# A Mamba block and its feed-forward: VectorE's first phase without a loop, chunk 0's skip behind chunk 1's mask, silu(z) and its product at new places

## The chip, the cores and the metric

The kernel runs on one core of a Trainium2 chip. The metric is the time of one execution in device microseconds (us). The engines work side by side and are held in step by semaphores alone: TensorE (PE, matmuls, with its weight loads as PEld), VectorE (DVE), ScalarE (ACT), GpSimd (POOL), and SyncE (SP), which here only issues DMAs.

## The reference

Input x has 2 sequences of 4096 tokens with 512 features, all in fp32. The first half is a Mamba2 layer on the normalised x:

```
zxbcdt = layernorm(x) @ in_proj_w.T
z, xBC, dt_raw = split(zxbcdt)                     # 1024, 1280, 16 columns
xBC = silu(conv_b + causal convolution of xBC, 4 taps)
x, B, C = split(xBC);  dt = softplus(dt_raw + dt_bias);  a = dt * -exp(A_log)
per chunk of 128 tokens and head of 64:
  y  = (C @ B.T * exp(cumsum differences) * causal * dt) @ x     # inside the chunk
  y += C @ state * exp(cumsum);  state = state * decay + (dt * decay_end * B).T @ x
y = (y + x * D) * silu(z);  y = y * rsqrt(mean(y*y) + eps) * norm_w
x = x + y @ out_proj_w.T
```

`x * D` is the skip. The second half is a feed-forward with ternary weights and a low-rank addition: h = xn @ w_fc + gate * (xn @ v.T @ fast_b.T @ u.T), then x + relu(h)^2 @ w_proj.

## The kernel before

The program has two phases, one behind the other. **Phase one** computes y with its skip and stores y and z to DRAM. **Phase two** loads both, forms y * silu(z), projects and runs the feed-forward. In both a unit is 256 tokens of one sequence, in two chunks of 128; there are 32 units (`UNITS`). Each engine has its own program, written out by hand in `step(u)`: a step finishes unit u and prepares unit n = u + 1 (projections, convolution, normalisation of the unit behind that). The order of the calls in `step` is the order of the engine's queue, and a wait holds up all that is queued behind it.

`over_units` (L88) runs `step` over the units: units 0 and 1 are written out, units 2 to 29 are the body of a hardware loop of 14 passes with two units each, units 30 and 31 are written out again. All five engines use it in both phases, each with a loop of its own.

The pieces that matter, in phase one: on DVE `mask_cb` (L881) begins a unit's step; `scale_inputs` (L892, L895) scales x by dt; `convolve` (L863) does three taps of the next unit's convolution, in five pieces; `mask(u, c, g)` (L904) multiplies half a chunk's decay matrix in `e_buf` by the masked C.B; `from_state` (L913) writes y from the state; `add_intra` (L936) adds the matmuls inside the chunk; `finish(u, c)` (L941) adds the skip `xd`, of 128 x 1024, to y and signals `y_ready`; `normalise` (L799) and `xn_low` (L807) prepare the unit after next; `decay_state` (L921) scales the state. On ACT `silu_x` (L672) takes the convolved parts, and `decay_exp` (L701, L705) makes the exponentials of `e_buf`; chunk 1's four exponentials stand behind the last `silu_x`, interleaved with z's copies and the softplus.

`y_ready` has two users. SP stores the chunk's y (L299) and then, in the same queue, spreads the next unit's row sums: a small store (L311), and, when that has landed, two loads that broadcast them into `e_buf` (L317). POOL computes the skip product `xd = x * D` (L372) for the next chunk, since there is one `xd` buffer.

In phase two: ACT's `open_gate` (L1504) waits for z and makes silu(z) in place; DVE's `gate_y` (L1547) waits for that and for y, and multiplies; PE transposes the result (`transpose_y`, L1399) at the start of the next step. `squared_relu` (L1512, L1516), `x_high` (L1496), `x_low` (L1603), `split_low_rank` (L1613 to L1618, which makes `zl`) and `output` (L1635, L1638) are the neighbours on ACT and DVE; PE's `down` (L1450) is the last projection. SP loads y and z of the unit after next (L1341, L1343), z when `gate_y` of the unit before has freed its buffer.

Of the kernel before, what the change touches and what calls it, by code (L numbers as in the profile page):

```python
# [41 lines left out]
UNITS = BATCH * SEQ // TOK  # L42
# [40 lines left out]
def wait(eng, signal, unit, k):  # L83

    value = unit.n * signal.per_unit + k
    if isinstance(value, int) and value <= 0:
        return
    eng.wait_ge(signal.sem, value)  # L88


def over_units(eng, step):

    for b in range(2):
        step(Unit(0, b))
    with eng.Fori(1, ITERS - 1) as it:
        for b in range(2):
            step(Unit(it, b))
    for b in range(2):
        step(Unit(ITERS - 1, b))


def mm3(pe, out, parts_l, parts_r, first=True, last=True):
# [27 lines left out]
def phase1(nc, x, w_in, conv_w, conv_b, dt_bias, a_log, d_skip, ident_d, tri_d, acs_d, yg, zg):  # L130
    with ExitStack() as ctx:
# [156 lines left out]
        with nc.Block() as block:  # L288
# [482 lines left out]
            def _(dve):  # L771
# [126 lines left out]
                def mask(u, c, g):  # L898

                    wait(dve, e_ready, u, c * NQ + 2 * g + 2)  # L900
                    if g == 0:
                        wait(dve, cbm_ready, u, c + 1)
                    e = e_buf[:, c, 2 * g:2 * g + 2].rearrange("p q h i -> p (q h) i")
                    dve.tensor_tensor(e, e, cbm[:, c:c + 1, :].to_broadcast([P, 2 * QUAD, P]), ALU.mult  # L904
                                      ).then_inc(s_ready.sem, 1)
# [26 lines left out]
                def add_intra(u, c, g):  # L932
                    wait(dve, intra_ps, u, c * NQ + 2 * g + 2)
                    wait(dve, y_off, u, G2 * c + g + 1)
                    s = y[:, c, g * 512:(g + 1) * 512]
                    dve.tensor_tensor(s, ps_i[:, :], s, ALU.add).then_inc(y_intra.sem, 1)  # L936

                def finish(u, c):
                    wait(dve, xd_ready, u, c + 1)
                    wait(dve, y_intra, u, G2 * c + 2)  # L940
                    dve.tensor_tensor(y[:, c, :], y[:, c, :], xd[:, :], ALU.add).then_inc(y_ready.sem, 1)  # L941

                def step(u):
                    n = u.ahead(1)
                    more = n.exists()

                    def next_conv(i):
                        if more:
                            convolve(n, i)

                    mask_cb(u, 0)
                    scale_inputs(u, 0)
                    next_conv(0)
                    mask(u, 0, 0)
                    next_conv(1)
                    from_state(u, 0, 0)
                    next_conv(2)
                    from_state(u, 0, 1)
                    decay_state(u, 0)
                    mask(u, 0, 1)  # L960
                    add_intra(u, 0, 0)
                    next_conv(3)
                    add_state(u, 0, 0)
                    if more:
                        dt_bias(n)
                    next_conv(4)
                    if more:
                        keep_history(n)
                    add_state(u, 0, 1)
                    add_intra(u, 0, 1)  # L970
                    mask_cb(u, 1)
                    scale_inputs(u, 1)
                    if more:
                        dt_first(n)
                    if more:
                        statistics(n.ahead(1))
                    mask(u, 1, 0)
                    if more:
                        dt_second(n)
                    finish(u, 0)  # L980
                    from_state(u, 1, 0)
                    from_state(u, 1, 1)
                    if more:
                        normalise(n.ahead(1))
                    mask(u, 1, 1)
                    add_intra(u, 1, 0)
                    if more:
                        cum_copy(n)
                        xn_low(n.ahead(1), 0)
                    decay_state(u, 1)  # L990
                    add_state(u, 1, 0)
                    if more:
                        xn_low(n.ahead(1), 1)
                    add_intra(u, 1, 1)
                    add_state(u, 1, 1)
                    finish(u, 1)
# [42 lines left out]
                for c in range(CH):  # L1039
                    xn_low(u0.ahead(1), c)  # L1040
                cum_copy(u0)
                over_units(dve, step)


def phase2(nc, x, yg, zg, norm_w, w_out, w_fc, w_proj, u_t, v_lr, fast_bt, gate, ident_d, out):
    with ExitStack() as ctx:
# [60 lines left out]
        def flat(t):  # L1107
            return t.rearrange("p a b -> p (a b)")
# [223 lines left out]
        with nc.Block() as block:  # L1332
# [151 lines left out]
            @block.scalar  # L1484
            def _(act):
                def y_high(u, i):
                    wait(act, yT_ps, u, i + 1)

                    wait(act, o_ps, u.back(1), CH)
                    act.activation(flat(yT_hi[:, 2 * i:2 * i + 2, :]), ps_t[i % 2][:, :], ACT.Copy  # L1490
                                   ).then_inc(yT_hi_ready.sem, 1)

                def x_high(u, c):
                    wait(act, xT_ps, u, c + 1)
                    wait(act, up_ps, u.back(1), MF // 2)
                    act.activation(xnT_hi[:, :, c * P:(c + 1) * P],  # L1496
                                   ps_t[c][:, :].rearrange("p (k t) -> p k t", k=KD),
                                   ACT.Copy).then_inc(xT_hi_ready.sem, 1)

                def open_gate(u):  # L1500
                    if not u.exists():
                        return
                    act.wait_ge(z_loaded[u.b].sem, (u.it + 1) * 16)
                    act.activation(z_in[:, :, :], z_in[:, :, :], ACT.Silu).then_inc(z_open.sem, 1)  # L1504

                def squared_relu(u, i):
                    wait(act, up_ps, u, i + 1)

                    wait(act, r_lo_ready, u, i - 1)
                    for j in range(2):  # L1510
                        m = 2 * i + j
                        ins = act.activation(r[:, i % 2, j, :], ps_u[i % 2][:, j * TOK:(j + 1) * TOK],  # L1512
                                             ACT.Relu, scale=sfc[:, m:m + 1])
                    ins.then_inc(relu_done.sem, 1)
                    wait(act, relu_done, u, i + 1)
                    act.activation(r[:, i % 2], r[:, i % 2], ACT.Square).then_inc(sq_ready.sem, 1)  # L1516

                def step(u):
                    n = u.ahead(1)
                    more = n.exists()  # L1520
                    for i in range(MF // 2):
                        if more and i % 2 == 0:
                            y_high(n, i // 2)
                        squared_relu(u, i)
                    if more:
                        for c in range(CH):
                            x_high(n, c)
                    open_gate(n.ahead(1))

                u0 = Unit(0, 0)  # L1530
                open_gate(u0)
                for i in range(4):
                    y_high(u0, i)
                for c in range(CH):
                    x_high(u0, c)
                open_gate(u0.ahead(1))
                over_units(act, step)

            @block.vector
            def _(dve):  # L1540
# [90 lines left out]
                def output(u, c):  # L1631
                    wait(dve, down_ps, u, c + 1)

                    wait(dve, stored[c], u, 0)
                    dve.tensor_tensor(o_buf[:, c, :], ps_d[c][:, :], so[:, :], ALU.mult  # L1635
                                      ).then_inc(scaled.sem, 1)
                    wait(dve, scaled, u, c + 1)
                    dve.tensor_tensor(o_buf[:, c, :], o_buf[:, c, :], x1[:, u.b, c, :], ALU.add  # L1638
                                      ).then_inc(out_ready.sem, 1)

                def step(u):
                    n = u.ahead(1)
                    more = n.exists()
                    for i in range(MF // 2):
                        if more and i % 2 == 0:
                            y_low(n, i // 2)
                        split_squares(u, i)
                    if more:
                        mean_square(n)
                        for c in range(CH):  # L1650
                            residual(n, c)
                        normalise(n)
                    output(u, 0)
                    if more:
                        for c in range(CH):
                            x_low(n, c)
                        split_low_rank(n)
                    gate_y(n.ahead(1))
                    output(u, 1)

                def ternary_proj(k):
# [75 lines left out]
```

## Time and profile before

| | |
|---|---|
| median of 3 runs | 3107.32 us (3107.01 to 3108.23) |
| profiled execution | 3106.6 us, its span 3104.8 us |
| busy, share of the span | PE 95%, weight loads 80%, DVE 72%, ACT 56%, POOL 8% |
| mean granted clock of PE | 0.985 |
| phase one / two | to about 1488 us / from there |

Times in the rows are counted from the span's start. A share of busy time is a mean over two phases with different limits. "Idle before" is the time for which an engine had nothing to run, and the arrow behind it names what ended that; "issue" means that nothing in the profile did. The granted clock is given as a share of 2.4 GHz.

### The profile page before, as it was taken

What the parts mean: (1) busy time and instruction counts of PE and PEld (TensorE: products, weight loads), DVE (VectorE), ACT (ScalarE), POOL (GpSimd) and SP (SyncE); (2) the same over time, 40 slices, a digit from 0 to 9 for tenths busy, and PEclk for the clock granted to TensorE, in tenths of its full rate; (3) what the DMA queues carried; (4) which work ended last, traced back from release to release, by engine and by line L of the source; (5) the groups of instructions that cost most, each with busy time, mean ns of one, the idle gap of its engine ahead of it and who ended that gap; (6) DMA issues with size and microseconds to landing.
All of it is one profiled execution on the core that took longest, in us unless ns stands there. A gap on an engine that the chain in (4) does not pass through costs nothing.

```text
span 3104.8 us, 58344 instructions
## 1 busy us (share of the span) xinstructions
PE 2958.3 (95%) x20956; PEld 2497.8 (80%) x20956; DVE 2221.2 (72%) x4141; ACT 1724.7 (56%) x3518; POOL 240.6 (8%) x260
## 2 busy tenths in 40 slices
PE   8999999999999999998579999999999999999999
PEld 7887777777777877776368888888888888888888
DVE  6999889889988988998665555555555555555554
ACT  5787777878787787878523233333342333333423
POOL 0110110111011011101000000000000000000000
PEclk8999999999999999999879999999999999999999
DMA  3223312322331332233422122121121221221210
GB/s 125 97 95 116 123 70 114 123 110 81 116 123 69 115 123 110 80 116 109 166 82 82 45 78 81 44 78 58 63 81 44 78 81 44 78 81 41 81 54 14
DMA packets 82324, 269.07 MB, mean 87 GB/s; under 512 B 10624, under 2 KB 12032, under 8 KB 73488
## 3 DMA queue, kind: packets, MB, share of 16 engines
q1 hardware_dynamic: 82208, 267.85, 23.2%
q8 instruction: 33, 0.54, 0.1%
q14 instruction: 83, 0.68, 0.1%
HBM read 183.42 MB, written 84.41 MB: 86 GB/s over the span
## 4 chain that ended last, share of the span: by engine, by line
PE 45%; DVE 4%; issue 1%; DMA 0%; ACT 0%; DVEq 0%; POOL 0%; SPq 0%
PE q L1450 12%; PE q L109 12%; PE q L1439 8%; PE q L1438 8%; DVE y_in L1547 2%; PE q L1399 2%; PE q L1440 2%; PE q L1418 1%; PE q L119 1%; PE q L118 1%; DVE zl L1615 0%; DVE zl L1618 0%; DMA z_in<-gate_in_dram 0%; DVE zl L1613 0%; ACT z_in L1504 0%
## 5 line engine op out<-in xcount | busy, mean ns | idle before, releaser
L1438 PE MATMUL q<-x2T_hi,fc 128*128 128x256 f32 x2048 | 518.8, 286 | 0.0
L1439 PE MATMUL q<-x2T_lo,fc 128*128 128x256 f32 x2048 | 508.2, 281 | 0.0
L1450 PE MATMUL q<-proj,r_hi 128*128 128x512 f32 x1024 | 406.8, 397 | 0.0
L1450 PE MATMUL q<-proj,r_lo 128*128 128x512 f32 x1024 | 404.7, 395 | 0.0
L863 DVE SCALAR_TENSOR_TENSOR acc<-raw,cw,acc 128x256 f32<-128x256 f32 x960 | 392.9, 477 | 3.0 <-ACT acc L663 3.0
L109 PE MATMUL ps_x<-xnT_hi,w_hi 128*128 128x256 f32 x1280 | 388.5, 303 | 1.5 <-DVE xnT_lo L807 1.5
L1438 PEld LDWEIGHTS q<-x2T_hi,fc 128*128 128x128 f32 x2048 | 388.8, 190 | 0.0
L1439 PEld LDWEIGHTS q<-x2T_lo,fc 128*128 128x128 f32 x2048 | 388.4, 190 | 0.0
L701 ACT ACTIVATE e_buf<-e_buf,cum 128x128 f32<-128x128 f32 x1024 | 325.5, 393 | 64.7 <-DMA e_buf<-acs_dram 64.7
L109 PE MATMUL ps_x<-xnT_lo,w_hi 128*128 128x256 f32 x1280 | 360.9, 282 | 0.0
L109 PE MATMUL ps_x<-xnT_hi,w_lo 128*128 128x256 f32 x1280 | 360.9, 282 | 0.0
L1496 ACT ACTIVATE x2T_hi<-q 128x512 fp32r<-128x512 f32 x64 | 34.9, 597 | 565.1 <-PE q L1418 565.1
L1512 ACT ACTIVATE r<-q,sfc 128x256 f32<-128x256 f32 x512 | 214.7, 471 | 196.0 <-PE q L1440 194.4
L1625 DVE CAST r_hi<-r 128x512 fp32r<-128x512 f32 x256 | 109.5, 428 | 273.1 <-ACT r L1516 273.1
L109 PEld LDWEIGHTS ps_x<-xnT_hi,w_hi 128*128 128x128 f32 x1280 | 242.8, 190 | 17.1 <-issue 17.1
L109 PEld LDWEIGHTS ps_x<-xnT_lo,w_hi 128*128 128x128 f32 x1280 | 242.8, 190 | 15.4 <-issue 15.4
L109 PEld LDWEIGHTS ps_x<-xnT_hi,w_lo 128*128 128x128 f32 x1280 | 243.0, 190 | 0.0
L1450 PEld LDWEIGHTS q<-proj,r_lo 128*128 128x128 f32 x1024 | 192.2, 188 | 44.3
L1450 PEld LDWEIGHTS q<-proj,r_hi 128*128 128x128 f32 x1024 | 192.1, 188 | 43.6
L109 PE MATMUL ps_x<-w_hi,xnT_hi 128*128 128x512 f32 x512 | 222.7, 435 | 0.0
L109 PE MATMUL q<-wo_hi,yT_hi 128*128 128x512 f32 x512 | 203.6, 398 | 1.4 <-DVE yT_lo L1572 1.4
L109 PE MATMUL q<-wo_hi,yT_lo 128*128 128x512 f32 x512 | 203.3, 397 | 0.0
(188 smaller groups left out, 6225.5 us busy)
## 6 DMA issues: line engine op xcount, KB each, us to landing
e_buf<-acs_dram SPq DMA_DIRECT2D x64, 1024.0 KB, 5.6
gate_in_dram<-zs SPq DMA_DIRECT2D x32, 1024.0 KB, 8.0
gated_dram<-y SPq DMA_DIRECT2D x64, 512.0 KB, 3.2
y_in<-gated_dram SPq DMA_DIRECT2D x32, 1024.0 KB, 5.7
z_in<-gate_in_dram SPq DMA_DIRECT2D x32, 1024.0 KB, 7.7
x_in<-x_dram SPq DMA_DIRECT2D x32, 512.0 KB, 5.8
x<-x_dram SPq DMA_DIRECT2D x32, 512.0 KB, 3.6
out_dram<-o_buf SPq DMA_DIRECT2D x64, 256.0 KB, 2.1
```

The source lines that it names most:

```text
L109: ins = pe.matmul(out, parts_l[a][k], parts_r[b][k], start=first and k == 0 and j == 0, stop=last and k == n - 1 and j == 2)
L701: ins = act.activation(e_buf[:, c, q, h, :], e_buf[:, c, q, h, :], ACT.Relu, bias=cum[:, u.b, 0, c, head:head + 1], scale=-1.0)
L863: dve.scalar_tensor_tensor(acc[:, m, :], raw[:, m, tap:tap + TOK], cw[:, m, tap:tap + 1], acc[:, m, :], ALU.mult, ALU.add).then_inc(conv_s ...
L1399: ins = pe.transpose(ps_t[i % 2][:, o:o + P], y_in[:, u.b, c, (2 * i + m) * P:(2 * i + m + 1) * P], ident[:, :])
L1438: pe.matmul(dst, w, xnT_hi[:, k, :], start=(k == 0), stop=False)
L1439: pe.matmul(dst, w, xnT_lo[:, k, :], start=False, stop=False)
L1440: ins = pe.matmul(dst, lr_u[:, m * P:(m + 1) * P], zl[:, :], start=False, stop=True)
L1450: ins = pe.matmul(ps_d[c][:, :], t[:, f, c * P:(c + 1) * P], proj[:, f, :], start=(f == 0 and t is r_hi), stop=(f == MF - 1 and t is r_lo))
L1496: act.activation(xnT_hi[:, :, c * P:(c + 1) * P], ps_t[c][:, :].rearrange("p (k t) -> p k t", k=KD), ACT.Copy).then_inc(xT_hi_ready.sem, 1)
L1512: ins = act.activation(r[:, i % 2, j, :], ps_u[i % 2][:, j * TOK:(j + 1) * TOK], ACT.Relu, scale=sfc[:, m:m + 1])
L1547: dve.tensor_tensor(y_in[:, u.b, c, :], y_in[:, u.b, c, :], z_in[:, c, :], ALU.mult).then_inc(y_gated.sem, 1)
L1625: dve.tensor_copy(r_hi[:, 2 * i:2 * i + 2, :], r[:, i % 2]).then_inc(r_hi_ready.sem, 1)
```

## The change

```diff
+def every_unit(step):
+    for n in range(UNITS):
+        step(Unit(n // 2, n % 2))
...
 # phase one, VectorE's step(u)
                     if more:
                         dt_second(n)
-                    finish(u, 0)
                     from_state(u, 1, 0)
                     from_state(u, 1, 1)
                     if more:
                         normalise(n.ahead(1))
                     mask(u, 1, 1)
+                    finish(u, 0)
                     add_intra(u, 1, 0)
...
                 cum_copy(u0)
-                over_units(dve, step)
+                every_unit(step)
...
 # phase two, ScalarE's step(u)
                         squared_relu(u, i)
+                    open_gate(n.ahead(1))
                     if more:
                         for c in range(CH):
                             x_high(n, c)
-                    open_gate(n.ahead(1))
...
 # phase two, VectorE's step(u)
                         normalise(n)
+                    gate_y(n.ahead(1))
                     output(u, 0)
                     if more:
                         for c in range(CH):
                             x_low(n, c)
                         split_low_rank(n)
-                    gate_y(n.ahead(1))
                     output(u, 1)
```

In phase one DVE's program is written out for all 32 units, with no loop; the other engines keep theirs. In each of its steps chunk 0's skip moves from ahead of `from_state` of chunk 1 to behind the mask of chunk 1's second half. In phase two silu(z) of the unit after next moves ahead of `x_high`, and its product moves ahead of `output(u, 0)`. No computation is added or removed.

## Rows read from the trace of the kernel before

**Rows 1.** Waits of all engines: who for whom, us in total, times, longest.

```profile
DVE cbm L881 <- issue: 60.9, 13, 5.2
...
DVE e_buf L904 <- ACT e_buf L705: 40.7, 34, 2.7
...
ACT e_buf L701 <- DMA e_buf<-acs_dram: 64.7, 32, 4.2
```

**Rows 2.** Windows of two units: length, then busy us by engine as headed.

```profile
core 0: us, PE busy (x) PEld busy (x) DVE busy (x) ACT busy (x) POOL busy (x), PEclk, DMA share, GB/s
109.23:196.39 87.16, 86.19 (x723) 70.45 (x722) 82.84 (x156) 71.04 (x156) 12.16 (x8) 1.00 0.29 110
697.86:788.27 90.41, 86.31 (x721) 70.23 (x720) 81.46 (x154) 70.98 (x156) 11.07 (x8) 1.00 0.28 105
```

**Rows 3.** DVE's timeline, first instruction of units 2 and 30: start, us.

```profile
152.78 0.28 DVE L881 TENSOR_TENSOR cbm<-ps_y,tri 128x128 f32<-128x128 f32 x1
...
1417.82 0.28 DVE L881 TENSOR_TENSOR cbm<-ps_y,tri 128x128 f32<-128x128 f32 x1
```

**Rows 4.** Line L892 alone: ns min/median/max, first and last start.

```profile
L892 DVE TENSOR_TENSOR xdt<-x_tok,dt x64: 1211/1218/2953, 64.3 to 1475.3; 128x1024 f32<-128x1024 f32 x64
```

**Rows 5.** DVE's timeline in one unit of phase one.

```profile
726.91 1.22 DVE L941 TENSOR_TENSOR y<-y,xd 128x1024 f32<-128x1024 f32 x1
...
732.00 1.22 DVE L904 TENSOR_TENSOR e_buf<-e_buf,cbm 128x1024 f32<-128x1024 f32 x1 [1.15 <-ACT e_buf L705]
733.15 0.68 DVE L936 TENSOR_TENSOR y<-ps_i,y 128x512 f32<-128x512 f32 x1
...
735.00 1.22 DVE L921 TENSOR_TENSOR state<-state,ecum 128x1024 f32<-128x1024 f32 x1
```

**Rows 6.** ACT's timeline in the same unit, the last part of the convolved input.

```profile
718.83 0.63 ACT L672 ACTIVATE bcT<-acc 128x512 f32<-128x512 f32 x1 [0.85 <-DVE acc L863]
```

**Rows 7.** Timeline of POOL and SP in the same unit.

```profile
728.21 1.90 POOL L372 TENSOR_TENSOR xd<-x_tok,d_b 128x1024 f32<-128x1024 f32 x1 [1.24 <-DVE y L941]
...
734.35 0.34 SPq L311 DMA_DIRECT2D acs_dram<-acs_row  x1
```

**Rows 8.** DMA issues: times, KB each, median us to landing.

```profile
gated_dram<-y SPq DMA_DIRECT2D x64, 512.0 KB, 3.2
...
z_in<-gate_in_dram SPq DMA_DIRECT2D x32, 1024.0 KB, 7.7
...
acs_dram<-acs_row SPq DMA_DIRECT2D x32, 16.0 KB, 1.4
```

**Rows 9.** PE's waits in phase two from 1630 us on.

```profile
PE q L1399 <- DVE y_in L1547: 16.3, 30, 0.6
```

**Rows 10.** DVE's timeline in one unit of phase two.

```profile
2299.18 0.69 DVE L1635 TENSOR_TENSOR o_buf<-q,so 128x512 f32<-128x512 f32 x1 [3.15 <-PE q L1450]
...
2306.41 2.36 DVE L1547 TENSOR_TENSOR y_in<-y_in,z_in 128x1024 f32<-128x1024 f32 x2
```

**Rows 11.** PE's timeline at the end of that unit and early in the next.

```profile
2307.69 0.40 PE L1450 MATMUL q<-proj,r_hi 128*128 128x512 f32 x1
2307.93 0.39 PE L1450 MATMUL q<-proj,r_lo 128*128 128x512 f32 x1
2308.83 0.66 PE L1399 MATMUL q<-ident,y_in 128*128 128x128 f32 x4 [0.51 <-DVE y_in L1547]
...
2313.60 0.60 PE L1399 MATMUL q<-ident,y_in 128*128 128x128 f32 x4
```

**Rows 12.** ACT's and SP's timeline there and in the next unit.

```profile
2299.52 1.09 ACT L1496 ACTIVATE x2T_hi<-q 128x512 fp32r<-128x512 f32 x2 [17.60 <-PE q L1418]
2300.49 1.92 ACT L1504 ACTIVATE z_in<-z_in 128x2048 f32<-128x2048 f32 x1
...
2312.11 0.37 SPq L1343 DMA_DIRECT2D z_in<-gate_in_dram  x1
...
2328.79 0.63 ACT L1516 ACTIVATE r<-r 128x512 f32<-128x512 f32 x1
```

**Rows 13.** A window of phase one with the lower granted clock (columns as in rows 2).

```profile
435.30:438.70 3.40, 3.40 (x11) 2.37 (x12) 3.40 (x8) 2.18 (x4) 0.00 (x0) 0.50 0.00 0
```

## The prediction, made before the change was run

> **What bounds the kernel now.** I read the waits first, then windows that lay two equal stretches side by side, then each phase's timeline by engine. The waits name one idle time that no work explains: VectorE (DVE) stood still 60.9 us in 13 pieces in front of the first instruction of its unit, `mask_cb` (L881), until "issue", so nothing in the profile released it [rows 1]. Phase one's loop has 14 passes, two units each (2 to 29), and so 13 jumps back.
>
> The windows price a jump. Two units of straight code (109.23 to 196.39) take 87.16 us, 43.58 each; two units with a jump (697.86 to 788.27) take 90.41 us, with TensorE (PE) busy equally long, 86.19 and 86.31 us [rows 2]. Unit 2 starts at 152.78 and unit 30 at 1417.82 [rows 3]: 28 units in 1265.0 us, where 28 x 43.58 is 1220.2. The 13 jumps cost 44.8 us. That is less than 60.9, since the unit behind a jump is shorter. A part of the shortening has a row: `scale_inputs` (L892) takes 2.95 us at most and 1.21 at least [rows 4]; the long ones stand beside the product `xd` of GpSimd (POOL), which behind a jump is over before DVE goes on.
>
> What sets 43.58 in a straight unit? DVE waits at L904, the mask of chunk 1's second half, 1.15 us for ScalarE's (ACT's) exponential [rows 5]; the waits count 34 of these, 40.7 us [rows 1]. ACT entered that stretch at 718.83, released by DVE's last convolution (L863) after 0.85 us [rows 6], and its timeline has no gap from there until it releases the mask at 732.00: 13.2 us. Behind the mask DVE has no wait until the next unit's last convolution; PE hangs on DVE there too, since its program waits for `add_intra` (L936) and `xn_low` (L807) before it goes on to the next unit's projections. So the unit is a ring: ACT's 13.2 us, the mask, DVE's work behind it (beside it PE's, through `xn_low`), and back to ACT. DVE's work during ACT's 13.2 us is covered, with 1.15 us to spare; **what stands behind the mask is paid in full.**
>
> In phase two PE is the bound. It stops once per unit, at the transposes of the next gated y (L1399), for the product with silu(z) on DVE (L1547): 30 stops, 16.3 us [rows 9].
>
> **Part 1, the loop.** 13 jumps go, with their 44.8 us. No engine instruction is added; the loop's 28 units stand in the program one behind the other. That straight code runs at 43.58 has been seen: units 1 and 2 run ahead of any jump [rows 2]. PE, ACT, POOL and SP keep their loops. Late next, where DVE isn't: ACT's first exponential waits for the broadcast rows of `e_buf` in every unit, 32 times, 64.7 us [rows 1], so 2 us of each of ACT's jumps are covered. Bounds: 38 us, if 0.5 us per pass of other engines' jumps come to light (44.8 - 13 x 0.5), to 46. The row's 60.9 is excluded, because the shorter unit goes with the jump. I take -44.
>
> **Part 2, chunk 0's skip behind the mask.** `finish(u, 0)` (L941, 1.22 us, at 726.91) lies inside ACT's 13.2 us and costs nothing there [rows 5]. Taken out, DVE reaches the mask earlier and waits about 2.3 us instead of 1.15; the mask still starts at 732.00. Behind it, an instruction of 1.22 us lets the next one start after 1.15, as the mask itself does (732.00 to 733.15) [rows 5]. So `add_intra` (L936), `xn_low` and all that follows come 1.15 us later, and PE waits for both. No cover is left: 31 unit starts lie behind such a mask, 31 x 1.15 = **+35.6 us**. (In the last unit the order alone changes.)
>
> What the step releases moves too. SP's store of chunk 0's y waits for it, and in SP's order it stands ahead of the small store of the row sums (L311, now issued at 734.35 [rows 7]), on which the loads of `e_buf` hang. The y store would issue at 734.4 and land 3.2 us later, at 737.6; the row sums would issue 1.15 later than now, at 735.5, and land by themselves 1.4 us later, at 736.9 [rows 8]. Bounds: 0.7 us per unit if the small store must end behind the large one, 0 if not. I take 0: of the 34 waits at L904 [rows 1] 32 are those of the second mask of chunk 1, so a unit's first exponentials, which hang on `e_buf`, come in time for DVE today in all but two cases; by what margin no row tells.
>
> POOL is moved past the mask as well: `xd` of chunk 1 waits for the skip (now 728.21, for 1.90 us [rows 7]). It would run from 734.45, 0.08 behind the skip's end as now, to 736.35. Beside it stand `add_intra`, the copies of the sums and `xn_low`, which read PSUM, and then `decay_state` (L921), from 736.15 instead of 735.00 [rows 5]. Upper bound: the 1.74 us by which L892 is stretched under a whole overlap [rows 4]; lower bound 0. The overlap here is 0.2 us, so I take 0.07: 31 x 0.07 = +2.
>
> The Trainium skill, "SBUF — State Buffer", section "Who interferes with whom", says that a VectorE instruction with two SBUF inputs and a GpSimd instruction that reads SBUF exclude each other, the later one waiting for the earlier to end. By it `decay_state` waits for the last 0.2 us of `xd` and not more; were they to start together, the sum would be 31 x 1.74 = 54 us worse.
>
> **Part 3, phase two.** The silu of the next z (`open_gate`, 1.92 us) now stands behind the last square (to 2329.42) and ahead of `x_high`, where ACT idles 17.60 us [rows 12]; it is covered. It waits for z, issued at 2312.11 [rows 12] and landing 7.7 us later [rows 8], at 2319.8: ready. Queued behind it on ACT is `x_high` alone, some 15 us later.
>
> The product (`gate_y`, L1547, 2.36 us) moves from behind `split_low_rank` to the place ahead of `output(u, 0)`, where DVE waits 3.15 us for PE (L1635, at 2299.18) [rows 10]. It would run from 2296.0 to 2298.4, and `output` still starts at 2299.18. Queued behind it are `output`, `x_low` and `split_low_rank`, on which PE's next unit hangs; without the 3.15 us they would be 2.36 us late. The y of that unit is issued on SP just ahead of its z, so it has landed too. PE's transposes then find y gated some 10 us ahead. Late next there is `zl`, complete when the product starts now, at 2306.41 [rows 10]; PE needs it behind the transposes, at 2308.6. No stop is left.
>
> The gain: the last `down` matmuls start at 2307.69 and 2307.93, 0.24 apart, so the transposes could start at 2308.17 instead of 2308.83 [rows 11]: 0.66 us. The four take 0.66 us after a stop and 0.60 without one [rows 11], so 0.72 for this unit, whose printed idle time is 0.51. The mean idle time of the 30 is 16.3 / 30 = 0.54, 0.03 to 0.04 more: about 0.76 each. 30 x 0.76 = **-23 us**. Bounds: 16.3 if only the printed idle time returns, 24.
>
> **The sum.** -44 + 35.6 + 2 - 23 = -29.4 us. The profiled execution took 3106.6 us (span 3104.8 and 1.8 around it), 0.7 below the median of 3107.32, so **3078 us** from the median. With the bounds at one side: -46 + 35.6 - 24 = -34.4 (3073); at the other, the 0.7 at a third of its size: -38 + 35.6 + 2 + 31 x 0.23 - 16.3 = -9.6 (3098).
>
> **Rivals.** (A) The skip is free behind the mask too. That needs slack in ACT's 13.2 us or in DVE's run behind the mask. Against it: in every unit DVE waits at that mask for ACT, never ACT for the mask's place. 3107.3 - 44 - 23 = 3040.
>
> (B) What DVE's jumps hid comes to light: with one engine straight, the jumps of the other four set the pace, and half of part 1 is lost: 3078 + 22 = 3100. For it: four loops stay. Against it: PE and ACT show no wait of several us until "issue" at a jump.
>
> (C) Slower than before, by PE's clock. The moved skip adds a pause of over 1 us per unit to PE in front of L514, between transposes and small matmuls. In this trace the granted clock once stood at 0.50 (1.2 GHz) for the 3.40 us from 435.30 [rows 13]. If each unit got such a stretch and PE lost half of it, 31 x 1.7 = 53 us: 3131. It decides from 29.4 / 31 = 0.95 us per unit on. Against it: the two units with a jump of the second window show 1.00 [rows 2], though PE idles 4.1 us in them.
>
> The Trainium skill, "TensorE: Matmul & The Clock Gate", section "HAM oscillation — how this bites in real kernels", says that matmuls in bursts with pauses between them fall back to half clock again and again. That is rival C; the trace bears it out in one stretch and not in the windows [rows 2].
>
> **How the numbers follow.** Forecast 0.68, A 0.12, B 0.12, C 0.08. The forecast and B hold 0.80: the range goes up to 3102 for B, and down to 3058, half way to A, for a skip that costs half of its 35.6. A measurement of this kernel tells about 0.2%, 6.2 us, from no change. Faster than 3101.1: forecast, A and a little over half of B, less the forecast's upper tail, 0.82; the same 0.10; slower 0.08.
>
> **What would show it.** Right: no idle time until "issue" at L881; the wait at chunk 1's second mask up from 1.15 to 2.3 us or more; unit starts of phase one about 44.8 us apart, all alike; a PE wait of about 1 us for L936 in each unit; no PE stop at L1399 from phase two's second unit on. Wrong: units of 43.6 us (A), longer and shorter units in turn (B), stretches of clock 0.50 in phase one (C), or an `output(u, 0)` that starts behind the product instead of behind PE.

## The result and the profile after

| | before | after |
|---|---|---|
| median of 4 runs | 3107.78 us (3107.01 to 3110.16) | 3088.77 us (3085.11 to 3091.08) |
| ratio | | 0.9936 (0.9919 to 0.9954) |
| profiled execution, its span | 3106.6, 3104.8 us | 3085.1, 3083.3 us |
| mean granted clock of PE | 0.985 | 0.983 |

19.0 us were gained where 29.4 were forecast: inside the range, 10.8 us later than the predicted time. Line numbers are higher by 6 than in the kernel before (L881 is now L887, L904 is L910, L1399 is L1405).

The waits of all engines in the changed kernel, as in [rows 1]:

```profile
DVE e_buf L910 <- ACT e_buf L711: 96.4, 37, 3.8
...
ACT e_buf L707 <- DMA e_buf<-acs_dram: 71.7, 32, 4.4
...
PE ps_i L520 <- DVE y L942: 30.8, 31, 1.7
...
PE q L1405 <- DVE y_in L1553: 21.1, 2, 16.9
```

The 60.9 us until "issue" ahead of `mask_cb` are gone. The wait at the mask went from 40.7 to 96.4 us. PE stops 31 times at L520 for `add_intra`, a mean of 0.99 us, where it hardly stopped before. The 30 stops at the transposes of phase two [rows 9] are gone; the two that are left are those of its first units.

DVE's timeline around that mask in one unit, and PE's at the same place:

```profile
685.00 1.23 DVE L910 TENSOR_TENSOR e_buf<-e_buf,cbm 128x1024 f32<-128x1024 f32 x1 [2.90 <-ACT e_buf L711]
686.14 1.22 DVE L947 TENSOR_TENSOR y<-y,xd 128x1024 f32<-128x1024 f32 x1
687.28 0.68 DVE L942 TENSOR_TENSOR y<-ps_i,y 128x512 f32<-128x512 f32 x1
...
689.12 1.30 DVE L927 TENSOR_TENSOR state<-state,ecum 128x1024 f32<-128x1024 f32 x1
```

```profile
688.02 0.69 PE L520 MATMUL ps_i<-xdt,e_buf 128*64 128x64 f32 x16 [0.94 <-DVE y L942]
689.35 0.63 PE L409 MATMUL ps_t<-ident,xn 128*128 128x128 f32 x4 [0.65 <-DVE xnT_lo L813]
```

The skip stands behind the mask and moves `add_intra` 1.14 us back (686.14 to 687.28). `decay_state` (L927) takes 1.30 instead of 1.22 us, beside POOL's product. PE now stops twice in a row, for 0.94 and 0.65 us.

The first instruction of units 2 and 30 (as [rows 3]), then windows of two units and of 3.4 us (columns as in [rows 2]):

```profile
153.87 0.28 DVE L887 TENSOR_TENSOR cbm<-ps_y,tri 128x128 f32<-128x128 f32 x1
...
1416.46 0.28 DVE L887 TENSOR_TENSOR cbm<-ps_y,tri 128x128 f32<-128x128 f32 x1
```

```profile
739.00:828.70 89.70, 86.44 (x722) 70.50 (x721) 81.91 (x155) 71.13 (x156) 11.00 (x8) 1.00 0.28 106
873.60:965.00 91.40, 87.92 (x722) 72.01 (x721) 82.12 (x155) 71.46 (x156) 10.19 (x8) 0.98 0.27 105
914.70:918.10 3.40, 3.40 (x29) 3.28 (x27) 3.30 (x6) 1.74 (x4) 0.00 (x0) 0.50 0.64 265
```

Most units last 44.78 to 44.94 us (half of 89.70 is 44.85); the forecast had 44.80. But 28 units took 1416.46 - 153.87 = 1262.6 us, and 28 x 44.80 is 1254.4: **8.2 us too many**. Four units lasted 46.3 us, 1.47 more than the rest, and one 45.5. Just ahead of each of the four the granted clock stood at 0.50 (1.2 GHz) for 3.4 us: from 419.7, 914.7, 1095.6 and 1276.5. The second window holds one of these stretches, and the third is the stretch itself. What PE did before it fell:

```profile
913.98 0.63 PE L409 MATMUL ps_t<-ident,xn 128*128 128x128 f32 x4 [0.65 <-DVE xnT_lo L813]
914.53 1.03 PE L520 MATMUL ps_i<-xdt,e_buf 128*64 128x64 f32 x16
915.49 1.97 PE L467 MATMUL ps_x<-ident,acc 128*128 128x128 f32 x8
```

The small matmuls of L520 that took 0.69 us above take 1.03 here, and the transposes of L467 1.97 instead of 1.09. All four stretches begin 0.7 to 0.9 us behind the end of the second of PE's two stops. 4 x 1.47 + 0.7 for the one unit of 45.5 make 6.6 of the 8.2 us. From the profiled execution before, the forecast is 3106.6 - 29.4 = 3077.2, and this one took 7.9 us more: 7.4 in units 2 to 29 (the sum had taken -44 where 44.8 stood) and 0.8 in phase two; 1.4 us were won ahead of unit 2 and some 0.9 lost behind unit 30. The other three executions had mean clocks of 0.980 to 0.982 and took 3 to 6 us more.

In phase two, DVE (the product and the next `output`) and PE's last `down` with the transposes behind it:

```profile
2332.82 2.35 DVE L1553 TENSOR_TENSOR y_in<-y_in,z_in 128x1024 f32<-128x1024 f32 x2
2336.16 0.69 DVE L1641 TENSOR_TENSOR o_buf<-q,so 128x512 f32<-128x512 f32 x1 [0.98 <-PE q L1456]
```

```profile
2298.12 0.40 PE L1456 MATMUL q<-proj,r_lo 128*128 128x512 f32 x1
2298.35 0.60 PE L1405 MATMUL q<-ident,y_in 128*128 128x128 f32 x4
```

`output(u, 0)` still waits for PE, 0.98 us, so the product is hidden. The transposes start 0.23 us behind the last `down`, without a stop. A unit of phase two takes 46.80 us instead of 47.54: 30 x 0.74 = 22 us.

### The profile page after: what moved, and what is told of

It reads as the page before. It is cut to its first block and busy times, and to the rows that moved or that the text cites. A ratio compares the mean times of both kernels' runs of the same rounds, so it can differ in the third digit from the quotient of the medians.

```text
span 3083.3 us, 57153 instructions
## 1 busy us (share of the span) xinstructions
PE 2956.6 (96%) x20956; PEld 2506.2 (81%) x20956; DVE 2222.9 (72%) x4141; ACT 1722.4 (56%) x3518; POOL 236.4 (8%) x260
## 5 line engine op out<-in xcount | busy, mean ns | idle before, releaser
L1456 PEld LDWEIGHTS q<-proj,r_hi 128*128 128x128 f32 x1024 | 192.1, 188 | 43.8
L910 DVE TENSOR_TENSOR e_buf<-e_buf,cbm 128x1024 f32<-128x1024 f32 x128 | 155.3, 1213 | 96.5 <-ACT e_buf L711 96.4
L1496 ACT ACTIVATE yT_hi<-q 128x512 fp32r<-128x512 f32 x128 | 74.9, 585 | 258.8 <-PE q L1405 258.8
```

Source lines behind the costliest of these rows:

```text
L1456: ins = pe.matmul(ps_d[c][:, :], t[:, f, c * P:(c + 1) * P], proj[:, f, :], start=(f == 0 and t is r_hi), stop=(f == MF - 1 and t is r_lo))
```

## The experiments

The theory after this comparison: each step of the sum held, and what is missing is the clock. The skip's new pause of PE brings stretches of 0.50, which the sum priced at zero. The rival: the missing us lie in what the skip released late, the rows of `e_buf` behind the store of y, or POOL's product.

| run | change | us | ratio to before | less than before | unit, us | longest stop of PE in a usual unit, us | stretches of 0.50, 100 to 1400 us |
|---|---|---|---|---|---|---|---|
| after | all three parts | 3088.77 | 0.9936 (0.9919 to 0.9954) | 19.0 | 44.85 | 0.99 | 4 |
| e9_after_again | the same | 3091.75 | 0.9948 (0.9934 to 0.9961) | 17.5 | 44.9 | 1.03 | 6 |
| e1_unroll | part 1 | 3062.54 | 0.9858 (0.9843 to 0.9873) | 43.8 | 43.63 | 0.53 | 0 |
| e2_skip | part 2 | 3156.61 | 1.0166 (1.0152 to 1.018) | -50.3 | 43.2, 50.2 | 1.30 | 17 |
| e3_phase2 | part 3 | 3085.86 | 0.9928 (0.9915 to 0.9942) | 20.5 | as before | as before | 3 |
| e4_no_skip | parts 1 and 3 | 3040.08 | 0.9786 (0.9773 to 0.98) | 66.3 | 43.62 | 0.53 | 0 |
| e5_fill | after, pause filled | 3083.55 | 0.9929 (0.9915 to 0.9942) | 22.5 | 44.97 | 0.64 | 1 |
| e6_double | after, pause doubled | 3148.59 | 1.0136 (1.012 to 1.0151) | -42.6 | 45.92, 47.4 | 2.07 | 22 |
| e10_spare | e4, work behind `xn_low` | 3073.26 | 0.9889 (0.9874 to 0.9904) | 36.0 | 44.66 | 0.64 | 0 |
| e8_late_skip | e4, chunk 1's skip later | 3065.43 | 0.9869 (0.9854 to 0.9884) | 40.6 | 44.4 | 1.02 | 0 |

"Less than before" goes by the kernel before as timed beside each set (3107.78, 3106.34, 3106.02 and 3109.26 us). The stop is the mean of the row at which PE stops longest in each unit; e5_fill has two of 0.64. In the changed kernel, e2_skip, e5_fill and e6_double a second stop, of 0.65 us at L409, follows 0.7 us behind the first. The kernel before has 2 stretches there.

**The parts one by one.** Part 1 alone:

```diff
-                over_units(dve, step)
+                every_unit(step)
```

> Part 1 alone: VectorE's phase one without a loop, the skip and phase two as before. The theory (the jumps cost what the windows of before showed, and nothing that they hid comes to light): units of 43.6 us all alike, no idle time until "issue" ahead of mask_cb, 3107.8 - 44 = 3063 us (3059 to 3069). Rival, the other four engines' jumps show: longer and shorter units in turn, half of it lost, 3085 us.

3062.54 us, 43.8 less. The theory's units and the theory's time; the other engines' loops bring nothing to light. DVE's first instruction of units 2 and 30 there, 28 x 43.64 us apart:

```profile
153.02 0.28 DVE L887 TENSOR_TENSOR cbm<-ps_y,tri 128x128 f32<-128x128 f32 x1
...
1374.88 0.29 DVE L887 TENSOR_TENSOR cbm<-ps_y,tri 128x128 f32<-128x128 f32 x1
```

Part 2 alone, with the loop kept:

```diff
-                    finish(u, 0)
                     from_state(u, 1, 0)
...
                     mask(u, 1, 1)
+                    finish(u, 0)
```

> Part 2 alone: chunk 0's skip behind the mask of chunk 1's second half, with VectorE's loop kept. The theory (what stands behind the mask is paid in full): 31 x 1.2 = 37 us more, 3145 us, and in the changed kernel's manner some further us wherever the granted clock drops to 0.50 beside the new PE pause: 3145 to 3155. Rival, the jumps' slack swallows the skip in every second unit: 3107.8 + 19 = 3127 us.

3156.61 us, 50.3 more, 13 over the 37 that were put down for the length. The granted clock shows 17 stretches of 0.50, where the kernel before has 2. What one of them costs beside a jump can't be read off here: the passes of two units take 92.2 to 95.0 us, and those without a stretch are not the short ones. PE's waits and the clock from 100 to 1400 us:

```profile
PE ps_i L520 <- DVE y L942: 36.5, 28, 1.9
PE ps_t L409 <- DVE xnT_lo L813: 18.0, 28, 0.7
PE ps_y L505 <- DVE y L919: 13.8, 11, 1.8
```

```profile
100.00:1400.00 1300.00, 1229.60 (x10024) 1004.59 (x10024) 1125.20 (x2142) 993.40 (x2168) 150.35 (x110) 0.98 0.27 103
```

Here a pass has the stop at L520 and the jump's stops (L505) too. The time lies just above the range that was written down for it.

Part 3 alone:

```diff
+                    open_gate(n.ahead(1))
                     if more:
                         for c in range(CH):
                             x_high(n, c)
-                    open_gate(n.ahead(1))
...
+                    gate_y(n.ahead(1))
                     output(u, 0)
...
-                    gate_y(n.ahead(1))
                     output(u, 1)
```

> Part 3 alone: silu(z) and its product at their new places in phase two, phase one as before. The theory: the transposes of unit 2 to 30 come 46.80 us apart instead of 47.54, 30 x 0.74 = 22 us less, 3085.6 us. Rival, part of that gain is phase one's y and z landing otherwise: 3095 us.

3085.86 us, 20.5 less; between e1_unroll and e4_no_skip part 3 brings 66.3 - 43.8 = 22.5. Then everything but the skip (its two lines as in the kernel before):

> Parts 1 and 3, with chunk 0's skip in its old place ahead of from_state of chunk 1. The theory (the parts add up, and the skip is the only loss): 3107.8 - 44 - 22 = 3042 us; against the changed kernel 3088.8 - 3042 = 47 us less, of which 31 x 1.2 = 37 by the skip's own length and some 9 by the granted clock, which shows hardly a stretch of 0.50 between 80 and 1400 us here. Rival, the skip costs its length alone and the rest of the shortfall stays: 3050 us, with the stretches of 0.50 as many as in the changed kernel (4 there).

3040.08 us, 66.3 less, and no stretch of 0.50 from 100 to 1400 us. **This version beats both kernels.** The skip at its new place costs 66.3 - 19.0 = 47.3 us, or 48.8 by the repeated run, where part 2 was put at 37.6. The parts alone give -43.8 + 50.3 - 20.5 = -14.0, while all together gave -19.0 and -17.5. Of the difference 2.0 us stand at part 3 and the rest at part 2; why is not shown, and the executions of e2_skip alone spread from 3154 to 3165 us.

**The clock, by taking the pause away and by doubling it.** The changed kernel with one thing moved on PE, so that its pause at L520 has work in it:

```diff
+                    next_turned(2)
                     intra(u, 1, 2)
                     transpose_xn(n.ahead(1), 1)
                     intra(u, 1, 3)
-                    next_turned(2)
```

> The changed kernel with one thing moved on TensorE: the eight transposes of pairs 2's two tiles (next_turned(2), about 0.5 us) stand ahead of intra(u, 1, 2), in the pause of 0.94 us that the moved skip opened there; no work is added or removed. Theory (what the skip costs beyond 31 x 1.2 us is the stretches of granted clock 0.50 that the pause brings): the pause falls to about 0.45 us, hardly a stretch of 0.50 between 80 and 1400 us, units of 44.8 us all alike, 3040 + 37 = 3078 us (3075 to 3082). Rival, the 10 us lie elsewhere (the rows of e_buf, POOL): 3089 us, as the changed kernel, whatever the clock shows.

3083.55 us (3083.36 to 3084.09): one stretch is left, and the spread of some 5 us between executions is gone. The stop at L520 fell to 0.64 us (18.5 in 29), and the one stretch stands behind its longest, 1.25 us. Of the 10 us of the theory 3.5 to 5 came; most of the rest is a unit that is 0.12 us longer (44.97), 31 x 0.12 = 4, probably because the transposes now stand ahead of `intra`. This is the theory's direction and half of its size, just above its range.

The changed kernel with one more instruction of the skip's kind behind it:

```diff
                     mask(u, 1, 1)
                     finish(u, 0)
+                    wait(dve, st_ps, u, G2 * CH)
+                    dve.tensor_tensor(xdd[:, :], xdt[:, :], xdt[:, :], ALU.add)
```

> The changed kernel with twice the work behind the mask: a further VectorE instruction of the skip's kind and size (128 x 1024, two inputs in SBUF), whose result nobody uses, stands behind the moved skip. Theory (paid in full, and the longer pause of TensorE brings more stretches of granted clock 0.50): pause about 2.1 us, 3088.8 + 31 x 1.15 = 3124 us by the length alone, and with stretches as frequent as in e2_skip (17, some 25 us) up to 3150; units of 45.9 us where the clock holds. Rival, the clock has nothing to do with the pause: 3124 us and some 4 stretches, as in the changed kernel. Second rival, the skip met slack that a second one doesn't: over 3160 us without stretches.

3148.59 us. PE's waits and the clock over the same 1300 us:

```profile
PE ps_i L520 <- DVE y L942: 57.9, 28, 2.1
PE ps_t L409 <- DVE xnT_lo L813: 17.7, 28, 0.6
```

```profile
100.00:1400.00 1300.00, 1224.47 (x9934) 1003.56 (x9933) 1165.91 (x2149) 984.19 (x2153) 163.96 (x110) 0.97 0.28 102
```

The units without a stretch last 45.92, 1.07 more than 44.85, for the length; the others 47.4, about 1.48 more. 31 x 1.07 = 33 us, and 18 more stretches than in the changed kernel x 1.48 = 27: 60 of the 61.6 us (42.6 + 19.0) between the two kernels. All 22 stretches begin within 2.4 us of the end of the stop at L520, and so do those of the changed kernel. The rival with 3124 us falls, and so does the one without stretches.

The same added instruction in e4_no_skip, behind the last thing that PE waits for:

```diff
                         xn_low(n.ahead(1), 1)
+                    wait(dve, st_ps, u, G2 * CH)
+                    dve.tensor_tensor(xdd[:, :], xdt[:, :], xdt[:, :], ALU.add)
                     add_intra(u, 1, 1)
```

> e4_no_skip (3040 us) with the spare VectorE instruction of e6_double (128 x 1024, two inputs in SBUF, its result used by nobody) behind xn_low of chunk 1, that is behind the mask too, but behind the last thing that TensorE waits for there. Theory (VectorE is tight from the mask to its first convolution, where scale_inputs ends at 724.07 and ScalarE's acc at 724.02 in e4_no_skip): the length is paid, 31 x 1.15 = 36 us, but no pause opens at L520, so no stretches of 0.50 there: units of 44.75 us, 3076 us (3073 to 3080). Rival, only what stands ahead of xn_low is paid: 3040 us. Second rival, TensorE's pause only moves to another place and the clock drops there as in the changed kernel: 3086 us.

3073.26 us: 1.04 us per unit for an instruction of 1.22, units of 44.66 all alike, no stretch. PE's waits from 100 to 1400 us:

```profile
PE ps_t L409 <- DVE xnT_lo L813: 19.2, 30, 0.7
PE ps_t L409 <- DVE xn L805: 15.0, 29, 0.5
PE ps_i L520 <- DVE y L942: 5.3, 29, 0.2
```

PE stands still 1.34 us per unit here, but in three stops of 0.64, 0.52 and 0.18. Beside the 47.3 to 48.8 us of the skip, this instruction of the same size costs 66.3 - 36.0 = 30.3: the difference, 17 to 18.5 us, is what it costs to be ahead of `add_intra` and not behind `xn_low`; 31 x (1.22 - 1.04) = 5.6 of it is length. In the two profiles the spans differ by 12.2 us, and there length (5.6) and clock (four stretches, 5.9) account for 11.5 of it. In the medians 11 to 13 us stand beside the length; the six or seven stretches of e9_after_again would be 9 to 10 of them, and the rest stays open.

The changed kernel once more:

> The changed kernel itself, once more beside the runs of this set. Theory: 3088.8 us, with a spread of some us from execution to execution, wider than in e1_unroll (0.9 us) and e5_fill (0.7 us), since the number of stretches of granted clock 0.50 differs from one execution to the next; mean granted clock 0.980 to 0.983, the lower the longer. Rival: spread and clock as in e5_fill, and the 5 us between the two kernels are one of chip or day.

3091.75 us (3090.73 to 3096.05), mean granted clock 0.980 to 0.982, 6 stretches from 100 to 1400 us and a further one at 1418. Its units 2 to 30 take 4.4 us more than in the first profile. The two stretches more are 2.9 of it; 1.5 us stay open. The wide spread came as expected (5.3 us), and the clock explains the larger part of what the two profiles differ by.

**The cover of part 3.** The changed kernel with silu(z) back behind `x_high`, its product left at the new place:

```diff
-                    open_gate(n.ahead(1))
                     if more:
                         for c in range(CH):
                             x_high(n, c)
+                    open_gate(n.ahead(1))
```

> The changed kernel with the first half of part 3 undone: silu(z) stands behind x_high again, its product stays ahead of output(u, 0). Theory: ScalarE reaches silu(z) only behind x_high, which ends some 1.3 us after the last down, so the product ends near 2304.8 in the old count and not at 2298.4; output, x_low and split_low_rank stand behind it, 5.6 us late, zl comes at 2312 where TensorE wants it at 2308.6: 3.4 us of stop per unit, 3088.8 + 22 + 30 x 3.4 = 3213 us (3190 to 3290). Rival, output and zl have the slack: 3089 us.

3269.91 us, ratio 1.0528 (1.0512 to 1.0544): the mechanism, and a price that missed by 57 us. DVE and PE in one unit:

```profile
2332.09 2.36 DVE L1553 TENSOR_TENSOR y_in<-y_in,z_in 128x1024 f32<-128x1024 f32 x2 [6.50 <-ACT z_in L1510]
2334.37 0.68 DVE L1641 TENSOR_TENSOR o_buf<-q,so 128x512 f32<-128x512 f32 x1
```

```profile
2337.03 0.44 PE L124 MATMUL q<-x2T_hi,lr_v 128*48 128x256 f32 x1 [3.72 <-DVE x2T_lo L1609]
```

DVE stands 6.50 us for silu(z), and PE 3.72 us for `x_low` behind it; 3.4 had been put down. But phase two, which in the changed kernel runs at full clock from 1597 to 3082 us, now has 30 stretches of 0.50, one at each of these stops and 143 us together. The 29 units from the third on take 169.6 us more than in the changed kernel; PE's stops are 108.4 of it, and the other 61 go with the clock: 0.44 us per us of stretch, where phase one's 1.47 of 3.4 is 0.43. The expectation left that term out, the same mistake as in the prediction. Against it, the 22 us that it put back for the transposes did not come, since PE does not wait there in this run.

**Two tries to go below e4_no_skip.** In e4_no_skip, chunk 1's skip taken away from behind the mask, into the next unit (SP's store of that chunk moves along, not shown):

```diff
+                    if u.n:
+                        finish(u.back(1), 1)
                     add_intra(u, 0, 1)
...
                     add_state(u, 1, 1)
-                    finish(u, 1)
+                    if not more:
+                        finish(u, 1)
```

> Parts 1 and 3 as in e4_no_skip, and the other way round for chunk 1's skip: it leaves the stretch behind the mask and goes into the next unit, behind keep_history, where ScalarE's run to the mask covers it (SP's store of that chunk goes with it, behind the load). Theory (what stands behind that mask is paid in full, so taking 1.15 us and POOL's stretch of scale_inputs away from there shortens the unit until TensorE's own 43.1 us of work are the bound): units of 43.1 to 43.3 us, 3040 - 31 x 0.4 = 3028 us (3023 to 3034). Rival, the wait at the mask in e4_no_skip (about 1.15 us) is used up, VectorE reaches the mask late, and POOL's product stretches the scaling of chunk 1 instead: 3040 us or up to 3060.

3065.43 us, ratio 0.9869 (0.9854 to 0.9884), 40.6 less than before and so 25.7 worse than e4_no_skip. Its DVE waits from 100 to 1400 us, and PE's two at L412 (line numbers 3 higher than in the changed kernel):

```profile
DVE acc L872 <- ACT acc L672: 81.0, 30, 3.8
DVE e_buf L913 <- ACT e_buf L714: 14.5, 30, 1.2
```

```profile
PE ps_t L412 <- DVE xn L808: 29.7, 29, 1.5
PE ps_t L412 <- DVE xnT_lo L816: 6.6, 29, 0.5
```

In e4_no_skip DVE waits for ScalarE's part of a convolution once in all these units, 0.5 us: the two arrive together. Freed of the skip there, DVE stands 81.0 / 30 = 2.7 us per unit for it. And ahead of the mask the skip eats into the cover (the wait at the mask falls from 1.14 to 0.48 us), `normalise` (L808) comes late, and PE stops 1.02 us for it. The theory (3028) falls; the rival had the direction, though the wait at the mask is not used up and the time lies 5 us beyond its 3060. One thing here bears on the clock: PE's stop of 1.02 us is as long as the changed kernel's, the next one (0.23 us) comes some 4 us later, and there is no stretch of 0.50 in these 29 units.

Three arcs shortened at once, again in e4_no_skip: `next_turned(2)` into PE's last pause, `xn_low` of chunk 1 ahead of `add_state`, the last convolution directly behind the fourth:

```diff
                     intra(u, 1, 2)
+                    next_turned(2)
                     transpose_xn(n.ahead(1), 1)
...
                     next_conv(3)
+                    next_conv(4)
                     add_state(u, 0, 0)
...
+                        xn_low(n.ahead(1), 1)
                     add_state(u, 1, 0)
```

> e4_no_skip with TensorE's last pause of 0.52 us per unit (before transpose_xn of chunk 1) filled by next_turned(2), xn_low of chunk 1 ahead of add_state(u, 1, 0), and the last convolution directly behind the fourth. Theory (the unit is a ring of which TensorE's 43.1 us of work are the floor): units of 43.2 us, 3040 - 31 x 0.4 = 3027 us (3024 to 3036). Rival, another arc of the ring is as long (the row sums' way through DRAM to e_buf, ScalarE's run of 13.2 us): 3040 us.

3059.26 us, ratio 0.9844 (0.983 to 0.9857), 16.3 worse than e4_no_skip; theory (3027) and rival (3040) both miss. The pause that was filled is gone from the waits, and another has come, 17.9 / 30 = 0.60 us per unit, for the `add_state` that now stands behind the convolution:

```profile
PE ps_y L486 <- DVE state L935: 17.9, 30, 0.7
```

Which of the three edits costs what wasn't tried apart.

## Why the prediction was right in part, point by point

**Part 1, -44.** Measured -43.8, by itself. The row "issue" overstated it (60.9), the windows priced it. Rival B is out: units of 43.6 all alike with four engines still in loops.

**Part 2, +35.6 for the length and +2 beside POOL.** The units without a stretch show 44.78 to 44.94 where 44.80 was forecast. `decay_state` (from 689.12) is stretched by 0.08 us beside the last 0.22 of POOL's product (687.44 to 689.34); 0.07 was put down. By the section of the Trainium skill that the prediction weighed ("SBUF — State Buffer", "Who interferes with whom") it would wait for the product's end, an estimate of 0.22 us. The trace agrees that the overlap is paid for and no more than it; the size is the measured 0.08. That SP's rows cost nothing agrees with these units too, but no run took that order apart. The wait at the mask grew to 2.9 us and not to 2.3: POOL's product no longer runs beside `normalise`, whose two instructions take 0.99 us in that unit of the changed kernel and 1.60 in e4_no_skip. It lies ahead of the mask and earns nothing.

**The step that failed is the clock's, in part 2.** The prediction saw the pause ("a pause of over 1 us per unit to PE in front of L514"), and then made it rival C, which comes in every unit or not at all, 31 x 1.7 = 53 us with a chance of 0.08, and put it at zero in the sum. The runs show what lies between: 4 stretches in one profile of the changed kernel, 6 or 7 in another, each 1.47 us: 6 to 10 us. With that term the forecast would have been 3084 to 3088. That 3088.77 lies in the range even so is luck in part: the upper end, 3102, was drawn for rival B, which did not come.

Its reason against was that windows with jumps show 1.00 "though PE idles 4.1 us in them" [rows 2]. That is a sum over several stops; in the kernel before, the one that DVE's lateness opens at a jump (L499) is 1.8 us at the longest. And the one stretch that the prediction quoted [rows 13] stands behind just such a stop, as does the other one of that trace, from 1251.1:

```profile
435.15 1.98 PE L499 MATMUL ps_y<-xdd,b_tok 128*128 128x512 f32 x2 [1.82 <-DVE y L913]
...
1250.59 1.64 PE L499 MATMUL ps_y<-xdd,b_tok 128*128 128x512 f32 x2 [1.83 <-DVE y L913]
```

The stretches begin 0.1 and 0.5 us behind the ends of these stops: 2 of the 13 from 100 to 1400 us. So the trace before had a price between all and nothing. At that share, and with the prediction's 1.7 us, an estimate for the new pause is 31 x 2/13 x 1.7 = 8 us, the size that came. In e2_skip, with jumps and pause together, 14 of the 17 stretches stand behind the pause and 3 behind a stop at L505 (L499 before).

The section of the Trainium skill that stood beside rival C ("TensorE: Matmul & The Clock Gate", "HAM oscillation — how this bites in real kernels") names the right danger. The traces bear it out in its direction: the clock falls at pauses, though not at each. The longest stop alone does not order the runs. No unit has a stretch at 0.53 us (e1_unroll, e4_no_skip), at 0.64 beside 0.18 (e10_spare) or at 1.02 with nothing near it (e8_late_skip); one in 29 has it at 0.64 beside 0.64 (e5_fill), 4, 6 and 9 in 29 at 1.0 beside 0.65 (the changed kernel twice, and e7_gate_only's phase one), 22 in 28 at 2.07 beside 0.65 (e6_double). That the second stop makes the difference to e8_late_skip was not tried by itself; the work around the stop differs there too.

**Part 3, -23.** -20.5 alone, -22.5 on top of part 1, 22 in the trace; the steps on cover held, and e7_gate_only shows what the cover is worth. `output` waits 0.98 us for PE, so the product is hidden, as forecast.

**Rivals.** A, the skip free behind the mask, is out: 47 to 49 us. C's sign, stretches of 0.50 in phase one, came in 4 of 29 units and not in all. "What stands behind the mask is paid in full" holds for what was added there (1.22 and 1.04 us per unit), but not the other way round: e8_late_skip took such an instruction away from there and was 25.7 us slower, since it displaced others.

## What to carry to other kernels

A stop of TensorE has two prices, its length and its clock: look at each stop and at what stands close to it, not at a sum of idle time over whole units, and put the second price into the sum as a share of the units (the trace before had one, 2 stops of 13) instead of leaving it to a rival that is all or nothing. An instruction that has to stand on the path goes behind the last thing that TensorE waits for; here an instruction of 1.2 us cost 30 us there, and the skip, of the same size, 47 to 49 ahead of it. The move that loses here was hidden in a change of three parts that gains as a whole, so run each part alone.

## What the runs showed of the hardware

With TensorE 96% busy, two stops of 1.0 and 0.65 us, 0.7 us apart in each unit of 45 us, are followed in some units by a stretch of 3.4 us at granted clock 0.50, and in others not, and one execution differs from the next (4, 6 and, in e7_gate_only, whose phase one is the same, 9 stretches in 29 units). With 2.07 and 0.65 us it is 22 of 28 units, and two of the stretches last 6.8 us; with phase two's single stop of 3.7 us (e7_gate_only) it is every unit. e10_spare's shorter stops do it in no unit, and neither does e8_late_skip's one of 1.02 us. Each stretch costs 1.47 us in phase one, a little less than the 1.7 of work that 3.4 us at half speed lose.

The stops of 1.8 us that the jumps open (L499 of the kernel before) are followed by a stretch in 2 of 13 cases, and in 3 of 13 in e3_phase2: about the share of the changed kernel's pairs, 4 to 9 of 29. Open is what decides in which of the units the clock falls.
